# The first chunk of a running softmax cut in two, and small VectorE steps moved

## The edit

The first four tiles of chunk 0 become a chunk of their own, numbered HEAD = -1, with its own maximum, shift, exponentials, products (in the odd bank pair) and merge. Chunk 0 keeps tiles 4 to 9; VectorE shifts two of them and GpSimd four. `fold_head` makes the maximum of tiles 0 to 3 in three instructions. Counters that were indexed by chunk are now indexed by `group(s) = s + 1`. `selections` moves from behind chunk 1's shift to just behind `fold_head`, and `norm_rest` moves ahead of `maxima(1)`. Chunk 1's shift now stands ahead of all of chunk 2's maximum, and chunk 1's products wait for the merge of HEAD. The turns and spreads stand at other tiles, and the two small loads on ScalarE's queue change places.

```diff
+HEAD = -1
+HELP[0] = FIRST + 2
...
+        def group(s):
+            return s - HEAD
+
+        def first_tile(s):
+            return FIRST if s == 0 else 0
...
         def shift_parts(s):
-            return FIRST_SHIFTS if s == 0 else ((0, HELP[s]),)
+            return FIRST_SHIFTS if s == HEAD else ((first_tile(s), HELP[s]),)
...
             def run_maxima(s, first=1, end=RUN - 1):
...
                     if s:
                         dve.wait_ge(rows_loaded[s % SLOTS], 16 * row_fills(s))
+                        dve.wait_ge(run_steps, s * RUN + n - 1)
                     else:
-                        dve.wait_ge(first_rows_loaded[min(n, len(FIRST_LOADS) - 1)], 16)
-                    dve.wait_ge(run_steps, s * RUN + n - 1)
+                        dve.wait_ge(first_rows_loaded[n], 16)
+                        dve.wait_ge(run_steps, 2)
                     dve.tensor_tensor(pair, x_rows_of(s, 2 * n, 2 * n + 2), pair, ALU.max).then_inc(run_steps, 1)
+
+            def fold_head():
+                even, odd = (run_bank[:, r * C:(r + 1) * C] for r in range(2))
+                last = [x_rows_of(0, r, r + 1).rearrange("p a c -> p (a c)") for r in (FIRST - 2, FIRST - 1)]
+
+                dve.wait_ge(run_begun, 1)
+                dve.wait_ge(first_rows_loaded[1], 16)
+                dve.tensor_tensor(run_max[:], even, last[0], ALU.max).then_inc(run_steps, 1)
+                dve.tensor_tensor(odd, odd, last[1], ALU.max).then_inc(run_steps, 1)
+                dve.wait_ge(run_steps, 2)
+                dve.tensor_tensor(run_max[:], odd, run_max[:], ALU.max).then_inc(run_folded, 1)
...
             def merge(s):
-                dve.wait_ge(rescale_ready, CT * (s + 1))
-                dve.wait_ge(product_done, s + 1)
+                dve.wait_ge(rescale_ready, CT * (group(s) + 1))
+                if s == HEAD:
+                    dve.wait_ge(head_done, 1)
+                else:
+                    dve.wait_ge(product_done, s + 1)
...
-            run_maxima(0)
+            fold_head()
+            selections()
+            maxima(HEAD)
+            run_maxima(0, RUN - 2)
+            help_shift(HEAD)
             fold_run(0)
             norm_scales()
             maxima(0)
...
             help_shift(0)
             run_maxima(1)
             fold_run(1)
+            norm_rest()
             maxima(1)
+            merge(HEAD)
+            help_shift(1)
             run_maxima(2, 1, 3)
-            help_shift(1)
-            selections()
-            norm_rest()
             run_maxima(2, 3)
             fold_run(2)
...
-            for dst, src in ((ident[:], identity), (vec[:], vectors)):
+            for dst, src in ((vec[:], vectors), (ident[:], identity)):
                 act.dma_start(dst, src).then_inc(small_loaded, 16)
-            begin_run(0)
+            begin_run(HEAD)
...
+            begin_run(0)
+            scales(HEAD)
+            exponentials(HEAD, 0)
             scales(0)
             begin_run(1)
             exponentials(0, 0)
...
-            MAXIMA_AT = {0: ((3, turn_maxima, 1), (4, spread_m, 1), (9, turn_maxima, 2)),
-                         1: ((1, spread_m, 2), (7, turn_maxima, 3))}
+            MAXIMA_AT = {0: ((7, turn_maxima, 1), (8, spread_m, 1)),
+                         1: ((2, turn_maxima, 2), (4, spread_m, 2), (9, turn_maxima, 3))}
...
-            turn_maxima(0)
-            spread_m(0)
+            turn_maxima(HEAD)
+            spread_m(HEAD)
...
+            pe.wait_ge(expo_ready, 1)
+            product_tiles(HEAD, 0, 1)
+            turn_maxima(0)
+            product_tiles(HEAD, 1, 2)
+            spread_m(0)
+            product_tiles(HEAD, 2, FIRST).then_inc(head_done, 1)
             for s in range(S):
 
-                pe.wait_ge(merged, CT * max(0, s - 1))
+                pe.wait_ge(merged, CT * max(0, s))
```

More of the change, by code:

```diff
@@ L308, in build @@
         product_done = sem("product_done")
+        head_done = sem("head_done")
         merged = sem("merged")
@@ L428, in splits, with expo_of @@
             return len([n for n in range(s + 1) if split_tiles(n)])
+        def group(s):
+            return s - HEAD
+        def first_tile(s):
+            return FIRST if s == 0 else 0
         def shift_parts(s):
-            return FIRST_SHIFTS if s == 0 else ((0, HELP[s]),)
+            return FIRST_SHIFTS if s == HEAD else ((first_tile(s), HELP[s]),)
         def helps(s):
-            return len(FIRST_SHIFTS) + s if s >= 0 else 0
+            return len(FIRST_SHIFTS) + s + 1 if s >= HEAD else 0
+        def expo_of(s):
+            return expo[max(s, 0) % EXPOS]
         def expo_parts(s):
@@ L745, in run_maxima @@
                 pair = run_bank.rearrange("p (r c) -> p r c", c=C)
-                dve.wait_ge(run_begun, s + 1)
+                dve.wait_ge(run_begun, group(s) + 1)
                 for n in range(first, end):
@@ L757, in fold_run @@
                 last = [x_rows_of(s, r, r + 1).rearrange("p a c -> p (a c)") for r in (TILES - 2, TILES - 1)]
-                dve.wait_ge(turned, s)
+                dve.wait_ge(turned, group(s))
                 dve.wait_ge(run_steps, (s + 1) * RUN - 2)
@@ L766, in maxima @@
             def maxima(s):
-                dve.wait_ge(turned, s + 1)
-                dve.wait_ge(before_kept, s)
-                dve.tensor_reduce(chan_max[:, s % SLOTS, :], turned_view[:, :, 0:P + 1], AX.X, ALU.max).then_inc(
+                dve.wait_ge(turned, group(s) + 1)
+                dve.wait_ge(before_kept, group(s))
+                dve.tensor_reduce(chan_max[:, group(s) % SLOTS, :], turned_view[:, :, 0:P + 1], AX.X, ALU.max).then_inc(
                     chan_max_ready, 1)
             def help_shift(s):
-                dve.wait_ge(m_row_ready, s + 1)
+                dve.wait_ge(m_row_ready, group(s) + 1)
                 dve.wait_ge(product_done, max(0, s - EXPOS + 1))
                 for first, end in shift_parts(s):
-                    dve.tensor_tensor(expo[s % EXPOS][:, first:end], x_rows_of(s, first, end), m_bank[:, 0:C].rearrange(
+                    dve.tensor_tensor(expo_of(s)[:, first:end], x_rows_of(max(s, 0), first, end), m_bank[:, 0:C].rearrange(
                         "p (a c) -> p a c", a=1).broadcast_to([P, end - first, C]), ALU.subtract).then_inc(helped, 1)
@@ L799, in merge @@
             def merge(s):
-                dve.wait_ge(rescale_ready, CT * (s + 1))
-                dve.wait_ge(product_done, s + 1)
-                dve.wait_ge(merged, CT * s)
+                dve.wait_ge(rescale_ready, CT * (group(s) + 1))
[3 more added lines that the diff above has]
+                    dve.wait_ge(product_done, s + 1)
+                dve.wait_ge(merged, CT * group(s))
                 for t in range(CT):
@@ L805, in merge @@
                     dve.scalar_tensor_tensor(out=vqT[:, t, :] if s < S - 1 else chunk, in0=vqT[:, t, :],
-                                             scalar=rescale[:, s % SLOTS, t:t + 1], in1=chunk, op0=ALU.mult,
+                                             scalar=rescale[:, group(s) % SLOTS, t:t + 1], in1=chunk, op0=ALU.mult,
                                              op1=ALU.add).then_inc(merged, 1)
@@ L857, in _ @@
             merge(S - 1)
-            dve.wait_ge(merged, CT * S)
+            dve.wait_ge(merged, CT * (S + 1))
             dve.reciprocal(vq_scale[:], psum[:, 2:4, C]).then_inc(vq_steps, 1)
@@ L1149, in _ @@
                 pool.wait_ge(product_done, max(0, s - EXPOS + 1))
-                pool.wait_ge(m_row_ready, s + 1)
+                pool.wait_ge(m_row_ready, group(s) + 1)
                 first = HELP.get(s, 0)
-                pool.tensor_tensor(expo[s % EXPOS][:, first:TILES], x_rows_of(s, first), m_row[s % 2][:].rearrange(
+                pool.tensor_tensor(expo[s % EXPOS][:, first:TILES], x_rows_of(s, first), m_row[group(s) % 2][:].rearrange(
                     "p (a c) -> p a c", a=1).broadcast_to([P, TILES - first, C]), ALU.subtract).then_inc(shifted, 1)
@@ L1194, in begin_run @@
             def begin_run(s):
-                if s:
+                if s > 0:
                     act.wait_ge(rows_loaded[s % SLOTS], 16 * row_fills(s))
                 else:
-                    act.wait_ge(first_rows_loaded[0], 16)
-                act.wait_ge(run_folded, s)
-                act.activation(run_bank.rearrange("p (r c) -> p r c", c=C), x_rows_of(s, 0, 2), ACT.Copy).then_inc(
+                    act.wait_ge(first_rows_loaded[first_tile(s) // 2], 16)
+                act.wait_ge(run_folded, group(s))
+                act.activation(run_bank.rearrange("p (r c) -> p r c", c=C),
+                               x_rows_of(max(s, 0), first_tile(s), first_tile(s) + 2), ACT.Copy).then_inc(
                     run_begun, 1)
-            for dst, src in ((ident[:], identity), (vec[:], vectors)):
+            for dst, src in ((vec[:], vectors), (ident[:], identity)):
                 act.dma_start(dst, src).then_inc(small_loaded, 16)
-            begin_run(0)
```

(56 more changed lines are left out.)

## The computation

```python
N = H * W                                     # 160 * 160
v = x.reshape(B, C, N)                        # C = 256
key_sm = jax.nn.softmax(v, axis=1)
q_sm = jax.nn.softmax(v, axis=2)
vq = jnp.einsum('bcn,bdn->bcd', v, q_sm)      # the stage of the change
out = jnp.einsum('bcn,bcd->bnd', key_sm, vq)
out = gamma * out.reshape(B, C, H, W) + x
y = jnp.einsum('bchw,oc->bohw', out, conv_w) + conv_b[None, :, None, None]
# then a Haar transform, a 1x1 convolution, gates, a second 1x1 convolution,
# the inverse Haar transform, and y added
```

## The kernel as it stood

| | |
|---|---|
| time, median of 3 runs | 697.78 us |
| the profiled execution | 696.72 us |
| its span on the core of the timeline | 693.7 us |
| TensorE busy in the page's span of 693.3 us | 664.2 us (96%) |
| VectorE, ScalarE, GpSimd busy | 530.9, 409.8, 398.6 us |
| mean granted TensorE clock | 0.95 |

### One profiled run, no edit

How to read it: one execution, slowest core, us unless ns; L and a number is a source line. 1 busy time by engine, 2 the same in 40 slices (tenths; PEclk the granted TensorE clock), 3 DMA queues, 4 the chain that set the end, 5 groups by cost and what they waited for, 6 DMA issues and landing times.

```text
span 693.3 us, 11840 instructions; the slowest of 8 cores (692.6 to 693.7 us)
## 1 busy us (share of the span) xinstructions
PE 664.2 (96%) x4421; PEld 634.0 (91%) x4421; DVE 530.9 (77%) x930; ACT 409.8 (59%) x604; POOL 398.6 (57%) x171
## 2 busy tenths in 40 slices
PE   1799999999999999999999999999999999999995
PEld 1588988889999999999999999999999999889995
DVE  5877887698796866767666757868677788789997
ACT  4444654556667466555656646666555753686663
POOL 1376978778797655555462626355555551008875
PEclk9778888888899999999999999999999999999998
DMA  8934354363545538746465575854675354298975
GB/s 244 294 85 140 90 150 131 98 204 102 150 152 151 136 106 281 205 156 186 153 197 182 156 225 152 264 152 135 191 215 176 89 171 137 68 326 259 354 277 199
DMA packets 69847, 123.73 MB, mean 178 GB/s; under 512 B 3664, under 2 KB 60384, under 8 KB 66336
## 3 DMA queue, kind: packets, MB, share of 16 engines
q1 hardware_dynamic: 67952, 120.77, 56.6%
q10 hardware_dynamic: 1840, 2.22, 1.3%
HBM read 96.70 MB, written 26.28 MB: 177 GB/s over the span
## 4 chain that ended last, share of the span: by engine, by line
PE 93%; DVE 4%; DMA 1%; issue 1%; ACT 1%; SPq 0%; DVEq 0%; ACTq 0%
PE psum L1683 60%; PE psum L1601 18%; PE psum L1606 8%; PE psum L1634 2%; PE psum L1554 1%; DMA early_rows<-in_x_rows 1%; PE psum L1582 1%; PE psum L1763 1%; PE psum L1573 1%; PE psum L1787 1%; DVE block_parts L910 0%; DVE select L725 0%; DVE psum L753 0%; DVE key_maxT L722 0%; DVE out L887 0%
## 5 line engine op out<-in xcount | busy, mean ns | idle before, releaser
L1163 POOL TENSOR_TENSOR key_lo<-load_ring,key_hi 128x1024 fp32r<-128x1024 f32 (+1 forms) x57 | 108.4, 1919 | 151.5 <-ACT key_hi L1306 151.5
L1683 PE MATMUL psum<-vq_hi,key_hi 128*128 128x258 f32 x380 | 108.0, 284 | 0.4 <-DVE out L887 0.4
L1683 PE MATMUL psum<-vq_lo,key_hi 128*128 128x258 f32 x380 | 106.6, 280 | 0.0
L1683 PE MATMUL psum<-vq_hi,key_lo 128*128 128x258 f32 x380 | 106.5, 280 | 0.0
L1683 PE MATMUL psum<-o_hi,g_hi 128*128 128x320 f32 x304 | 94.5, 311 | 0.0
L1683 PE MATMUL psum<-o_lo,g_hi 128*128 128x320 f32 x304 | 94.3, 310 | 0.0
L822 DVE TENSOR_TENSOR load_ring<-load_ring,psum 128x1024 f32<-128x1024 f32 (+1 forms) x60 | 62.2, 1039 | 41.8 <-PE psum L1634 41.5
L1683 PE MATMUL psum<-o_hi,g_lo 128*128 128x320 f32 x304 | 94.2, 310 | 0.0
L887 DVE SCALAR_TENSOR_TENSOR out<-psum,attn_inv,out 128x256 f32<-128x256 f32 x200 | 87.6, 480 | 3.7 <-DVE attn_inv L883 0.2
L1169 POOL TENSOR_TENSOR o_lo<-out,o_hi 128x1280 fp32r<-128x1280 f32 x19 | 67.9, 3571 | 24.6 <-ACT o_hi L1317 24.6
L1306 ACT ACTIVATE key_hi<-load_ring 128x1024 fp32r<-128x1024 f32 (+1 forms) x57 | 51.6, 917 | 48.9 <-PE psum L1683 48.9
(11 more groups left out here) (248 smaller groups left out, 1861.5 us busy)
## 6 DMA issues: line engine op xcount, KB each, us to landing
out<-in_x_pos SPq DMA_DIRECT2D x20, 1280.0 KB, 7.7
load_ring<-in_x_keys SPq DMA_DIRECT2D x20, 1280.0 KB, 7.5
y_scratch<-y_out SPq DMA_DIRECT2D x20, 640.0 KB, 4.9
out<-result SPq DMA_DIRECT2D x19, 640.0 KB, 5.9
load_ring<-in_x_rows SPq DMA_DIRECT2D x8, 1280.0 KB, 7.6
late_rows<-in_x_rows SPq DMA_DIRECT2D x4, 1280.0 KB, 7.2
last_rows<-in_x_rows SPq DMA_DIRECT2D x4, 1280.0 KB, 7.6
more_y<-y_scratch SPq DMA_DIRECT2D x4, 1280.0 KB, 10.3
```

Source lines behind the costliest of these rows:

```text
L1163: pool.tensor_tensor(piece_of(by_place(key_lo_of(s)), n), piece_of(slot4(s % 2), n), piece_of(by_place(key_hi_of(s)), n).bitcast(F32), ALU ...
L1683: last = pe.matmul(dst, a, x, start=(i == 0 and a is a_hi and x is x_hi), stop=(i == len(pairs_) - 1 and a is a_lo))
```

## Timing with the edit

Change in run time: -4.1%.

The kernel after took 669.1 us, median of 10 runs (668.5 to 698.6), beside 697.5 us for the kernel before (10 runs, 695.9 to 740.2): a ratio of 0.959, 95% interval 0.958 to 0.960. 28.4 us are gone where 6.5 were forecast. To read the ratio one has to know that it leaves out runs in which some cores have a lower granted clock than others (691.8 and 698.6 us of the ten after, 723.8 and 740.2 us of the ten before), while runs in which all eight share a low one count, and the profiled run of the kernel before is such a one.

What follows compares the result with a forecast made beforehand. TensorE was taken to bound the kernel once started, with the path through VectorE up to 31 us. Start 3.8 - 2, gap 4.55 - 1, clock 1.5, less 0.5: about 6.5 us, giving 691.3 us, range 688.0 to 695.5.

Steps and rivals of the forecast that it cites:

- against 0.81 later: TensorE's granted clock after the slow products behind its 4.55 us wait; used as comparison for 0.50, no gain counted.
- the spell at 0.50: Granted clock of 0.50 for 4 us behind TensorE's wait before 31.18 us, making those products about 1.5 us long.
- the earlier start: First products near 12.2 instead of 16.03 us: 3.8 us, less 2 for transposes, merge and two more chains.
- the gap and the slow clock behind it: TensorE's wait before 31.18 us for chunk 2's maximum: 4.55 - 1, plus 1.5 of clock, less 0.5 for GpSimd's low halves.
- the moved selections take under 1 us at 7 us and open the gap: On VectorE, 4.3 us of selections shrink to under 1 while GpSimd is idle; TensorE's 4.55 us wait nearly goes.
- the head chunk starts the products near 12.2 us: The first four tiles' maximum needs only loads landing before 6 us, so products start about 3.8 us earlier.
- 1.8 us of it survive (3.8 less 2): At the start, 2 us of the 3.8 are given back for four short transposes, a merge and two more chains.
- a gain before 35 us reaches the end: TensorE is busy without a break from 35 to 200 us, so the about 6.5 us should reach the end.
- The way to the other side: TensorE half idle from 12 to 30 us, products before 35 us twice as long: 700 us; slower by over 2%: 0.02.

Runs made afterwards that it cites:

- the small steps moved alone: Kernel before with only the selections ahead of the first maximum and the bias steps ahead of chunk 1's reduction: 667.6 us against 674.8 (chip 2), 690.7 against 697.5 (chip 6).

## Looking back

### Why the prediction was wrong

**The main cause, which had no term in it.** The kernel before was held at a granted clock of 0.8125 on all eight cores from 25 to 186 us, and the kernel after, in its run at 668.6 us that was traced, was not. The prediction took the 0.81 as the pace of the stage ("against 0.81 later"), one that would stay, and priced only the waits and the spell at 0.50 against it. That is the step that failed: chunks of the same work go at 1.00 after 186 us in the very same trace, which the row of the clock in the page shows (8 in slices 4 to 11, 9 after): a chunk takes 10.07 us before and 8.52 after. What the drop is worth was measured in two ways. The kernel before took 697.5 us where it has the drop and 674.7 on two chips where its mean clock, 0.990 to 0.995, leaves no room for one: 22.8 us. Some 20 of them lie between 52 and 189 us, where neither kernel's TensorE waits for more than 0.3 us and the lead of the kernel after grows from 8.1 to 28.2 us. And in one execution of the kernel after, four cores with the drop ended 689.5 to 689.8 us after the start, and four without 664.7 to 666.7. Of the 28.4 us, then, 22.8 are the clock, and 697.5 - 22.8 - 669.1 = 5.6 are the schedule, the order of the work on the engines. That last number compares runs on different chips.

**The schedule, forecast at 6.5 us.** The terms of the forecast add up to 6.35: 1.8 for the earlier start, and 4.55 for the gap and the slow clock behind it (4.55 - 1 + 1.5 - 0.5). The 5.6 measured are close to that by luck, as one part gave more and the other less than nothing:

- That the moved selections take under 1 us at 7 us and open the gap was right. With the small steps moved alone the kernel took 667.6 us against 674.8: 7.1 us, on a chip without the drop. On one with it, 690.7 against 697.5: 6.8 us. That is more than the 4.55 forecast for this part. The spell at 0.50 that goes with the gap was put at 4 us and lasts 6.8 in the trace of the kernel before, from 30.1 to 36.9 us, 5.7 of them with products. The moved steps are the whole gain of the schedule.
- That the head chunk starts the products near 12.2 us was right to 0.1 us. That 1.8 us of it survive (3.8 less 2) was wrong. With the head chunk alone the kernel took 674.4 us against 674.8, and the kernel after, with both, took 669.1 where the small steps alone took 667.6. So the head chunk costs 1.5 us beside the steps (across chips). Its lead over the kernel with the small steps moved alone is lost by the end of chunk 1. The first products start at 12.21 us against 16.31 there, chunk 1's first products at 26.78 against 28.47, and its first products in halves at 34.86 against 33.70. For that kernel, on its slowest core, the rows are:

```profile
28.47 1.03 PE L1601 MATMUL psum<-load_ring,expo 128*128 128x258 f32 x4
...
33.70 0.47 PE L1606 MATMUL psum<-row_hi,expo_hi 128*128 128x258 f32 x1
```

By the transpose of chunk 4's maximum the kernel after is 0.8 us behind (43.4 against 42.6 us in the median over the cores). What took the lead is in part seen in the waits of TensorE from 10 to 290 us (in all, how many, the longest), first in the kernel after:

```profile
PE psum L1636 <- ACT expo L1275: 4.1, 2, 3.0
PE psum L1642 <- POOL expo_lo L1166: 1.9, 2, 1.6
PE psum L1607 <- DVE run_max L788: 0.9, 2, 0.5
```

and with the small steps moved alone:

```profile
PE psum L1573 <- DVE run_max L764: 12.3, 1, 12.3
PE psum L1601 <- ACT expo L1243: 2.1, 1, 2.1
PE psum L1606 <- POOL expo_lo L1135: 0.8, 1, 0.8
```

The 12.3, the 2.1 and the 3.0 us end before the first products or with their start. Behind them the kernel after waits 1.2 us for ScalarE's exponentials, 0.9 for VectorE's maxima and 1.9 for GpSimd's low halves, 4.0 us in all; the other waits 0.8 us. The rest of the lost lead, the extra transposes and the slow first products among it, was not measured apart. The slow first products are in both kernels: the four matmul instructions of one tile take 1.92 us at 14.48 and 1.03 at 22.61 in the kernel after, and before the change the first twelve took 4.72 us where later ones took 4.74 for twenty.

- That a gain before 35 us reaches the end was right: nothing of the lead is waited away later. It is 28.2 us at 161 us of the kernel after, and 28.4 in the time.

**The way to the other side** was that two more chains leave TensorE half idle and the clock falls there, as it did after 27 us in the kernel before. In that trace the 0.81 came at 25.2 us, with TensorE busy, and only the 0.50 came in the gap, at 30.1. After the change TensorE is busy for 15.7 of the 18 us from 12 to 30, against 12.0 in the kernel before. The clock recorded from 17.9 us on does not fall, and the time is far from 700 us.

**What is shown and what is not.** Shown: the clock's share, by one kernel with and without the drop on cores of one launch. Shown: the moved steps do not avoid the drop. With them alone all eight cores were low in four of four runs on a chip where the kernel before is too, while the kernel after, on the same chip, had no fall in two runs of five and a fall of four cores in three. So what avoids it, and not always, lies in the rest of the change: the head chunk, its earlier and broken first products and the order of chunk 1. That the moved steps are needed beside it is not excluded. Argued only: that the unbroken products from 16 us on, on eight cores at once, bring the drop, and that the slower, broken start of the kernel after is what spares it. The three kernels that would have told (the head chunk alone, its tiles in one stretch, and the kernel before with a transpose moved earlier) ran only on chips where even the kernel before has no drop on all cores. One result there stands against a simple account: with the head chunk alone, five of 21 runs had exactly two cores at a mean clock of 0.951 or 0.952 and 23 us behind, broken first products or not. Why chips differ, and why a drop takes some cores and not others, stays open.

### What to carry to other kernels

A granted clock that is even over a stretch is no property of the stage: look whether the same instructions run faster elsewhere in the trace, and give the forecast a branch in which that clock goes. Before a ratio is credited to a schedule, compare both kernels' mean clocks, and run the kernel before on another chip: here the change is worth 28 us on one, and I estimate under 6 on another (674.7 - 669.1). Small VectorE instructions with two SBUF inputs belong where GpSimd is idle: `select` took 2.24 us beside it and 0.21 without. Test the parts of a change apart: two moved lines gave all of the schedule's gain and the rebuilt first chunk none, yet on the chip with the drop only the kernel with the rebuilt chunk ran without it, in two runs of five.

### What the runs showed of the hardware

The granted clock had a third level beside 1.2 and 2.4 GHz: 0.8125, or 13/16. In the kernel before it came at 25 to 27 us on every core and lasted 160.7 us on core 5, a spell at 0.50 included; with the small steps moved alone, on core 1 of chip 6, from 25 us to between 186 and 187; in the kernel after on chip 6, on four cores, from 45 to 204 or 205 us. In each of these traces it is 159 to 162 us on every core that has it, and the clock rose again while TensorE stayed busy. The Trainium skill, page "TensorE: Matmul & The Clock Gate", section "Seeing it yourself", tells of a current limiter that takes a whole die to 13/16 and holds while the load lasts. The level agrees. The rest differs here, and the measurement decides: cores 2 and 3 fell while cores 0 and 1 of the same die did not, and the clock came back under load. On chips 2 and 4 the kernel before had a mean clock of 0.990 to 0.995 on all eight cores in 22 of 27 runs, against 0.950 with the drop.
